# x loaded half a batch earlier, summed in step 0 and squared in steps 4 and 5; the two transfers of the sums' trip two steps apart

## The chip, the core and the metric

The kernel runs on one core of a Trainium2 chip. A core has five engines that each run their own list of instructions and meet only through semaphores: TensorE (PE; its weight loads are shown as PEld), VectorE (DVE), ScalarE (ACT), GpSimd (POOL) and SyncE (SP), which here only issues transfers. 16 DMA engines carry the transfers. The metric is the time of one launch in microseconds (us) on the device, the median of several runs.

## The reference

For each of 32 images x (256 channels, 32 x 32 positions, f32) the reference computes, with c = 256 and n = 1024:

```python
g = x.reshape(b, w, h, 16 groups of the last axis)          # mean and variance over c, w and the group
z = (x - mean) / sqrt(var + 1e-5)
q, k, v = Wq z + bq, Wk z + bk, Wv z + bv                     # 1x1 convolutions
attention = softmax(q^T k + rel^T q, axis=-1)                 # n x n, rel = rel_h + rel_w
out = x + v attention^T
```

The group statistics are taken over all channels and all 32 rows of the picture, for 16 pairs of columns. So every partition of the core holds a part of each sum.

## The kernel before

An image is a batch `b`, and a batch is eight steps `s` = 0 to 7, one for each tile of 128 rows of the scores. Batch 0 is written out (`first_batch`), batches 1 to 28 run in a loop of two batches (`pair`), and batches 29, 30 ("late", which prepares no batch after the next) and 31 ("last") are written out again. f32 products are made of three products each: every matrix is split into a `_hi` part (rounded, by ScalarE) and a `_lo` part (the rest, by VectorE or POOL).

In step `s` of batch `b` the engines do this, each in its own fixed order:

- TensorE: `score_tile(b, s)` (12 matmuls of 512 columns, L421), `value_product` (12 matmuls, L443 to L445; a quarter of the product for one half of the rows, the second half in steps 2 to 5, the first in steps 6, 7 and in 0, 1 of the next batch), and one chunk of `u` (6 matmuls, L387 to L389; steps 0, 1, 5, 6) or `v` (12 matmuls of 256 columns, L402 to L404; steps 2, 3, 4, 7). `value_product(b, 6)` starts a new sum in the tile `sums`, so it waits until `finish(b-1, 1)` has read the old one; `value_product(b, 2)` waits in the same way for `finish(b-1, 0)`.
- VectorE: `row_max` (L825), `turned_low` (pt_lo, L810), `invert` (L830), then what the step has besides, then `turn` (the 32 x 32 transpose, L820), then the reading of the step's `u` or `v` chunk (L788, L802). Besides: `finish(b-1, h)` in steps 1 and 5 (L836), `z_low` in step 4, and the statistics below.
- ScalarE: `turned_high` (pt_hi, L585), `exponent` (L592), `normalise` (L598), `stage_high` (u_hi or v_hi), and in steps 3 and 4 `z_high`.
- SP: `move_pair(b, m)` after every second `turn`, m = 0 to 3: four transfers of 256 KB that bring the transposed blocks into `pt_raw`. Pairs 0 and 1 are read by `turned_high` from step 5 of the same batch on, pairs 2 and 3 from step 1 of the next. Between them SP issues `store` and `load_resid` (512 KB each) and `load_front(b + 2)` (1 MB, x of the batch after the next) at the head of the batch. `load_front(nb)` waits until both halves of `z_lo` of batch nb - 2 are done, since they read the same buffer.
- POOL: `u_low`, `scale_z` of the next batch, `z_low` of its second half, `centre` of the batch after the next.

The statistics of a batch to come take two trips. For the mean, `sum_x` (VectorE, 128x2048, L705) and `turn_part` make per-partition sums; `fold` (ScalarE, L565) adds them over a quad and issues a transfer of 128 x 4 bytes to DRAM (`by_quad`, L568); `spread_out` (ScalarE) waits until that has landed and issues a second transfer that brings it to all partitions (`everywhere`, L573); `over_quads` (VectorE, L718) adds the four quads, and `centre` subtracts the mean (VectorE one half, L753, POOL the other, L985). For the variance, ScalarE squares the centred x (`square`, L530), and `sum_squares` (VectorE, L710), `turn_part`, `fold`, `spread_out` and `over_quads` follow in the same way. In a loop batch before:

| step | VectorE | ScalarE |
|---|---|---|
| 0 | sum_squares(b+1), turn_part | fold(b+1) of the variance |
| 1 | | spread_out(b+1) of the variance |
| 2 | over_quads(b+1) of the variance | |
| 3 | sum_x(b+2), turn_part | fold(b+2) of the mean |
| 4 | | spread_out(b+2) of the mean |
| 6 | over_quads(b+2) of the mean, centre | |
| 7 | | square(b+2), both halves |

Of the kernel before, what the change touches and what calls it, by code (L numbers as in the profile page):

```python
# [64 lines left out]
def attention_block(nc, x, w_q, b_q, w_k, w_v, b_v, rel_h, rel_w, out):  # L65
    B, C, W, H = x.shape
    N = W * H
    KC = C // P
# [17 lines left out]
    with ExitStack() as ctx:  # L86
# [165 lines left out]
        def _(sp):  # L252
# [23 lines left out]
            def batch(b, z, first=False, load=True):  # L276
                if load:
                    load_front(b + 2, z)
                move_pair(b, 0)
                if first:  # L280
                    for h in range(2):
                        sp.dma_start(resid[:, h], x_dram[0, :, :, h * HALF:(h + 1) * HALF]).then_inc(resid_in[h], 16)
                else:
                    store(b - 1, 0)
                move_pair(b, 1)
                if not first:
                    load_resid(b, 0)
                move_pair(b, 2)
                if not first:
                    store(b - 1, 1)  # L290
                move_pair(b, 3)
                if not first:
                    load_resid(b, 1)
# [16 lines left out]
            batch(B - 3, 1)  # L310
# [200 lines left out]
        def _(act):  # L511
# [108 lines left out]
            def first_batch():  # L620
                for s in range(STEPS):
                    exponent(0, s, True)
                    normalise(0, s)
                    stage_high(0, s, "first")
                    if s in (2, 3):
                        z_high(1, 1, s - 2, True)
                    if s >= 5:
                        turned_high(0, s)
                    if s == 5:
                        fold(2, 0)  # L630
                    if s == 6:
                        spread_out(2, 0)
                for k in range(KC):
                    square(2, 0, k)

            def batch(b, z, part_of="middle"):
                last = part_of == "last"
                for s in range(STEPS):
                    turned_high(b, s)
                    exponent(b, s, False)  # L640
                    normalise(b, s)
                    if last and s == 7:
                        turned_high(B, 0)
# [3 lines left out]
                    if s == 0 and not last:  # L647
                        fold(b + 1, 1)
                    if s == 1 and not last:
                        spread_out(b + 1, 1)  # L650
                    if s == 3 and part_of == "middle":
                        fold(b + 2, 0)
                    if s == 4 and part_of == "middle":
                        spread_out(b + 2, 0)
                    if s == 7 and part_of == "middle":
                        for k in range(KC):
                            square(b + 2, z, k)
# [22 lines left out]
        def _(dve):  # L680
# [180 lines left out]
            def first_batch():  # L861
                for s in range(STEPS):
# [22 lines left out]
                    if s == 5:  # L885
                        sum_x(2, 0)
                        turn_part(2, 0)
                    if s in (3, 6, 7):
                        turn(0, s, True)
                stage_read_out(0, 7, "first", ("v",))  # L890
                turned_low(0, 7)
                over_quads(2, 0, mean, mean_done)
                centre(0, 2, 0, 0, "first")

            def batch(b, z, part_of="middle"):
                last, further = part_of == "last", part_of == "middle"
                for s in range(STEPS):
# [3 lines left out]
                    if s == 0 and not last:  # L901
                        sum_squares(b + 1)
                        turn_part(b + 1, 1)
# [6 lines left out]
                    if s == 3 and further:  # L910
                        sum_x(b + 2, z)
                        turn_part(b + 2, 0)
                    if s == 6 and further:
                        over_quads(b + 2, 0, mean, mean_done)
                        centre(b, 2, z, 0, part_of)
                    turn(b, s, False)
# [51 lines left out]
        def _(pool):  # L968
# [42 lines left out]
            def batch(b, z, part_of="middle"):  # L1011
# [6 lines left out]
                if part_of != "last":  # L1018
                    if part_of != "first":
                        scale_z(b, 1, (z + 1) % 2, part_of)  # L1020
                    z_low(b + 1, (z + 1) % 2)
                    u_low(b + 1, 0)
                    u_low(b + 1, 1)
                if part_of in ("first", "middle"):
# [32 lines left out]
```

## Time and profile before

| | before |
|---|---|
| median of 3 runs | 1843.75 us (1839.12 to 1848.34) |
| the profiled execution, its own time | 1839.98 us |
| its span, first to last instruction | 1838.2 us |
| mean granted TensorE clock | 0.996 |
| busy: PE, PEld, DVE, ACT, POOL | 97%, 81%, 78%, 61%, 32% of the span |
| DMA: moved, mean | 240.04 MB, 131 GB/s |

The busy share of an engine is an average over the whole span. Matmuls overlap in the pipeline (one lasts 0.39 us, the next starts 0.23 us later), so TensorE shows no idle time until it has run dry; a stall is a little longer than the idle time that is shown for it. In a timeline, what stands in brackets behind an instruction is the time its engine sat idle before it, and who ended that.

### The profile page before, as it was taken

What the parts mean: (1) busy time and instruction counts of PE and PEld (TensorE: products, weight loads), DVE (VectorE), ACT (ScalarE), POOL (GpSimd) and SP (SyncE); (2) the same over time, 40 slices, a digit from 0 to 9 for tenths busy, and PEclk for the clock granted to TensorE, in tenths of its full rate; (3) what the DMA queues carried; (4) which work ended last, traced back from release to release, by engine and by line L of the source; (5) the groups of instructions that cost most, each with busy time, mean ns of one, the idle gap of its engine ahead of it and who ended that gap; (6) DMA issues with size and microseconds to landing.
All of it is one profiled execution on the core that took longest, in us unless ns stands there. A gap on an engine that the chain in (4) does not pass through costs nothing.

```text
span 1838.2 us, 25203 instructions
## 1 busy us (share of the span) xinstructions
PE 1786.0 (97%) x8548; PEld 1496.4 (81%) x8548; DVE 1426.2 (78%) x1712; ACT 1121.4 (61%) x1529; POOL 585.7 (32%) x292
## 2 busy tenths in 40 slices
PE   7899999999999999999999999999999999999999
PEld 6788887778878788887887888888888887888888
DVE  6787777877878788787877877787877778877866
ACT  3666665656656566566665666666665665666654
POOL 4233332333323333233332333332333332333310
PEclk9999999999999999999999999999999999999999
DMA  3455556555565456555555555556545545555545
GB/s 105 128 131 132 128 133 144 116 130 128 130 144 137 112 132 142 144 127 110 142 132 140 132 121 142 128 130 156 127 111 138 148 129 132 130 133 129 130 113 127
DMA packets 138359, 240.04 MB, mean 131 GB/s; under 512 B 23648, under 2 KB 32096, under 8 KB 138336
## 3 DMA queue, kind: packets, MB, share of 16 engines
q1 hardware_dynamic: 119968, 235.19, 52.2%
q10 hardware_dynamic: 18368, 4.56, 1.7%
q8 instruction: 13, 0.21, 0.0%
q14 instruction: 10, 0.08, 0.0%
HBM read 71.90 MB, written 33.59 MB: 57 GB/s over the span
## 4 chain that ended last, share of the span: by engine, by line
DMA 28%; DVE 26%; PE 19%; ACT 12%; issue 10%; SPq 3%; DVEq 0%; POOL 0%; ACTq 0%; POOLq 0%
DMA by_quad<-folded 12%; DMA pt_raw<-blocks 10%; PE scores L421 7%; DVE pt_lo L810 7%; DMA everywhere<-by_quad 6%; ACT pt_hi L585 5%; DVE part L705 3%; SPq L265 3%; DVE part L710 3%; DVE u_sum L788 3%; DVE blocks L820 3%; PE sums L443 2%; PE sums L444 2%; PE sums L445 2%; ACT probs L592 2%
## 5 line engine op out<-in xcount | busy, mean ns | idle before, releaser
L810 DVE TENSOR_TENSOR pt_lo<-pt_raw,pt_hi 128x1024 fp32r<-128x1024 f32 x252 | 320.9, 1274 | 249.8 <-ACT pt_hi L585 249.8
L1008 POOL TENSOR_TENSOR u_lo<-u_sum,u_hi 128x512 fp32r<-128x512 f32 x126 | 162.7, 1292 | 842.6 <-ACT u_hi L552 842.6
L443 PE MATMUL sums<-pt_hi,v_hi 128*128 128x512 f32 x1008 | 397.5, 394 | 33.0 <-DVE resid L836 28.1
L444 PE MATMUL sums<-pt_lo,v_hi 128*128 128x512 f32 x1008 | 394.8, 392 | 0.0
L445 PE MATMUL sums<-pt_hi,v_lo 128*128 128x512 f32 x1008 | 394.7, 392 | 0.0
L585 ACT ACTIVATE pt_hi<-pt_raw 128x1024 fp32r<-128x1024 f32 x252 | 265.3, 1053 | 196.8 <-DMA pt_raw<-blocks 108.8
L592 ACT ACTIVATE probs<-scores,neg_max 128x1024 f32<-128x1024 f32 x256 | 283.0, 1105 | 123.0 <-DVE neg_max L825 121.5
L820 DVE STREAM_TRANSPOSE blocks<-probs 128x1024 f32<-128x1024 f32 x256 | 315.8, 1234 | 54.0 <-ACT probs L598 50.0
L598 ACT ACTIVATE probs<-probs,row_inv 128x1024 f32<-128x1024 f32 x256 | 295.2, 1153 | 80.9 <-DVE row_inv L830 80.9
L825 DVE TENSOR_REDUCE neg_max<-scores 128x1 f32<-128x1024 f32 x256 | 309.6, 1209 | 22.4 <-PE scores L421 22.3
L421 PE MATMUL scores<-z_hi,u_hi 128*128 128x512 f32 x1024 | 317.6, 391 | 3.0 <-DVE z_lo L769 3.0
L421 PE MATMUL scores<-z_lo,u_hi 128*128 128x512 f32 x1024 | 316.2, 390 | 0.0
L421 PE MATMUL scores<-z_hi,u_lo 128*128 128x512 f32 x1024 | 315.8, 390 | 0.0
L443 PEld LDWEIGHTS sums<-pt_hi,v_hi 128*128 128x128 f32 x1008 | 190.5, 189 | 83.9 <-issue 43.2
L552 ACT ACTIVATE u_hi<-u_sum 128x512 fp32r<-128x512 f32 x128 | 80.9, 632 | 275.6 <-DVE u_sum L788 275.6
L421 PEld LDWEIGHTS scores<-z_lo,u_hi 128*128 128x128 f32 x1024 | 192.3, 188 | 41.5
L421 PEld LDWEIGHTS scores<-z_hi,u_lo 128*128 128x128 f32 x1024 | 192.2, 188 | 40.9
L445 PEld LDWEIGHTS sums<-pt_hi,v_lo 128*128 128x128 f32 x1008 | 190.7, 189 | 40.2
L444 PEld LDWEIGHTS sums<-pt_lo,v_hi 128*128 128x128 f32 x1008 | 190.7, 189 | 38.8
L421 PEld LDWEIGHTS scores<-z_hi,u_hi 128*128 128x128 f32 x1024 | 184.0, 189 | 34.3 <-DVE z_lo L769 3.6
L997 POOL TENSOR_TENSOR front<-front,rstd 128x1024 f32<-128x1024 f32 x62 | 156.9, 2550 | 2.4
L404 PE MATMUL stage<-wvt_hi,z_lo 128*128 128x256 f32 x512 | 144.9, 283 | 0.0
(81 smaller groups left out, 2213.5 us busy)
## 6 DMA issues: line engine op xcount, KB each, us to landing
pt_raw<-blocks SPq DMA_DIRECT2D x512, 256.0 KB, 4.8
resid<-in_x SPq DMA_DIRECT2D x64, 512.0 KB, 5.9
out<-resid SPq DMA_DIRECT2D x63, 512.0 KB, 5.2
front<-in_x SPq DMA_DIRECT2D x30, 1024.0 KB, 8.0
everywhere<-by_quad ACTq DMA_DIRECT2D x60, 64.0 KB, 4.5
front<-in_x SPq DMA_DIRECT2D x4, 512.0 KB, 5.0
by_quad<-folded ACTq DMA_DIRECT2D x60, 0.5 KB, 8.3
out<-resid SPq DMA_DIRECT2D x4, 128.0 KB, 2.0
```

Source lines behind the costliest of these rows:

```text
L421: mm = pe.matmul(dst[n], w[:, k, i], m[:, z, k, n * HALF:(n + 1) * HALF], start=(k == 0 and w is u_hi and m is z_hi), stop=(k == KC - 1 an ...
L443: pe.matmul(sums[:, c, :], v_hi[:, t, w], pt_hi[:, slot, j, :], start=(t == 0), stop=False)
L444: pe.matmul(sums[:, c, :], v_hi[:, t, w], pt_lo[:, slot, j, :], start=False, stop=False)
L445: mm = pe.matmul(sums[:, c, :], v_lo[:, t, w], pt_hi[:, slot, j, :], start=False, stop=(t == T - 1))
L585: act.activation(pt_hi[:, slot].rearrange("p t (m c) -> p t m c", c=2 * Q32), of_tiles(pt_raw[:, h], 2 * quarter), ACT.Copy).then_inc(pt_h ...
L592: act.activation(probs[:, s % 2, :].rearrange("p (q t r) -> p q t r", q=QUADS, r=Q32), scores[s % 2][:].rearrange("p (t r q) -> p q t r", ...
L598: act.activation(probs[:, s % 2, :], probs[:, s % 2, :], ACT.Copy, scale=row_inv[:, s % 2:s % 2 + 1]).then_inc(normed, 1)
L810: dve.tensor_tensor(lo, of_tiles(pt_raw[:, h], 2 * quarter), hi.bitcast(F32), ALU.subtract).then_inc(pt_lo_done, 1)
L820: dve.transpose(blocks[:, slot, :, :, at], probs[:, s % 2, :].rearrange("p (q t r) -> p q t r", q=QUADS, r=Q32)).then_inc(turned, 1)
L825: dve.tensor_reduce(neg_max[:, s % 2:s % 2 + 1], scores[s % 2][:], AX.X, ALU.max, negate=True).then_inc(max_done, 1)
L997: pool.tensor_tensor(f, f, over_positions(rstd[:]), ALU.mult).then_inc(z_scaled[k], 1)
L1008: pool.tensor_tensor(u_lo[:, m, at], u_sum[:, c % 2, :], u_hi[:, m, at].bitcast(F32), ALU.subtract).then_inc(u_ready, 1)
```

## The change

x of batch b + 3 is loaded behind `load_resid(b, 0)`, after pair 1 of batch b, instead of at the head of batch b + 1. In a loop batch `sum_x(b+2)` stands in step 0, `fold` of the mean in step 0, its `spread_out` in step 2, `over_quads` and `centre` in step 3, the squares in steps 4 and 5, `sum_squares(b+2)` in step 6, `fold` of the variance at the end of step 7, and its `spread_out` in step 1 of the next batch, where `over_quads` of the variance stays in step 2. `spread_out` now stands ahead of `stage_high`. POOL's `centre` moves from the end of the batch to between `scale_z` and `z_low`. The first batch is rearranged to match. No instruction is added or taken away.

```diff
@@ -274,8 +274,8 @@
                 sp.dma_start(resid[:, h], x_dram[b, :, :, h * HALF:(h + 1) * HALF]).then_inc(resid_in[h], 16)
 
             def batch(b, z, first=False, load=True):
-                if load:
-                    load_front(b + 2, z)
+                if first:
+                    load_front(2, 0)
                 move_pair(b, 0)
                 if first:
                     for h in range(2):
@@ -285,6 +285,8 @@
                 move_pair(b, 1)
                 if not first:
                     load_resid(b, 0)
+                if load:
+                    load_front(b + 3, (z + 1) % 2)
                 move_pair(b, 2)
                 if not first:
                     store(b - 1, 1)
@@ -307,7 +309,7 @@
             with sp.Fori(0, B // 2 - 2) as pair:
                 batch(pair * 2 + 1, 1)
                 batch(pair * 2 + 2, 0)
-            batch(B - 3, 1)
+            batch(B - 3, 1, load=False)
             batch(B - 2, 0, load=False)
             batch(B - 1, 1, load=False)
             store(B - 1, 0)
@@ -626,12 +628,13 @@
                         z_high(1, 1, s - 2, True)
                     if s >= 5:
                         turned_high(0, s)
-                    if s == 5:
+                    if s == 3:
                         fold(2, 0)
-                    if s == 6:
+                    if s == 4:
                         spread_out(2, 0)
                 for k in range(KC):
                     square(2, 0, k)
+                fold(2, 1)
 
             def batch(b, z, part_of="middle"):
                 last = part_of == "last"
@@ -639,22 +642,21 @@
                     turned_high(b, s)
                     exponent(b, s, False)
                     normalise(b, s)
+                    if s == 1 and not last:
+                        spread_out(b + 1, 1)
+                    if s == 2 and part_of == "middle":
+                        spread_out(b + 2, 0)
                     if last and s == 7:
                         turned_high(B, 0)
                     stage_high(b, s, part_of)
                     if s in (3, 4) and not last:
                         z_high(b + 1, (z + 1) % 2, s - 3, False)
-                    if s == 0 and not last:
-                        fold(b + 1, 1)
-                    if s == 1 and not last:
-                        spread_out(b + 1, 1)
-                    if s == 3 and part_of == "middle":
+                    if s == 0 and part_of == "middle":
                         fold(b + 2, 0)
-                    if s == 4 and part_of == "middle":
-                        spread_out(b + 2, 0)
+                    if s in (4, 5) and part_of == "middle":
+                        square(b + 2, z, s - 4)
                     if s == 7 and part_of == "middle":
-                        for k in range(KC):
-                            square(b + 2, z, k)
+                        fold(b + 2, 1)
 
             prepare()
             prepare_high(0)
@@ -882,15 +884,18 @@
                         prepare_low(1, wvt_lo, wvt_hi, sums[:, 0, :])
                     if s == 4:
                         z_low(1, 1, 0)
-                    if s == 5:
+                    if s == 2:
                         sum_x(2, 0)
                         turn_part(2, 0)
+                    if s == 6:
+                        over_quads(2, 0, mean, mean_done)
+                        centre(0, 2, 0, 0, "first")
                     if s in (3, 6, 7):
                         turn(0, s, True)
                 stage_read_out(0, 7, "first", ("v",))
                 turned_low(0, 7)
-                over_quads(2, 0, mean, mean_done)
-                centre(0, 2, 0, 0, "first")
+                sum_squares(2)
+                turn_part(2, 1)
 
             def batch(b, z, part_of="middle"):
                 last, further = part_of == "last", part_of == "middle"
@@ -898,9 +903,9 @@
                     row_max(b, s)
                     turned_low(b, s)
                     invert(b, s)
-                    if s == 0 and not last:
-                        sum_squares(b + 1)
-                        turn_part(b + 1, 1)
+                    if s == 0 and further:
+                        sum_x(b + 2, z)
+                        turn_part(b + 2, 0)
                     if s in (1, 5):
                         finish(b - 1, s // 4)
                     if s == 2 and not last:
@@ -908,11 +913,11 @@
                     if s == 4 and not last:
                         z_low(b + 1, (z + 1) % 2, 0)
                     if s == 3 and further:
-                        sum_x(b + 2, z)
-                        turn_part(b + 2, 0)
-                    if s == 6 and further:
                         over_quads(b + 2, 0, mean, mean_done)
                         centre(b, 2, z, 0, part_of)
+                    if s == 6 and further:
+                        sum_squares(b + 2)
+                        turn_part(b + 2, 1)
                     turn(b, s, False)
                     if last and s == 7:
                         turned_low(B, 0)
@@ -1018,10 +1023,12 @@
                 if part_of != "last":
                     if part_of != "first":
                         scale_z(b, 1, (z + 1) % 2, part_of)
+                    if part_of == "middle":
+                        centre(b, 2, z, part_of)
                     z_low(b + 1, (z + 1) % 2)
                     u_low(b + 1, 0)
                     u_low(b + 1, 1)
-                if part_of in ("first", "middle"):
+                if part_of == "first":
                     centre(b, 2, z, part_of)
 
             prepare()
```

## Rows read from the trace of the kernel before

**Rows 1.** Busy by stretch: us, then PE, PEld, DVE, ACT, POOL busy (count), clock, DMA.

```profile
1474.50:1532.00 57.50, 55.10 (x265) 45.88 (x263) 43.97 (x53) 34.99 (x48) 18.61 (x9) 1.00 0.55 130
...
1532.00:1587.00 55.00, 55.00 (x265) 46.48 (x266) 44.69 (x53) 35.00 (x48) 18.63 (x9) 1.00 0.54 136
```

**Rows 2.** Waits of TensorE from 100 to 1800 us: total, times, longest.

```profile
PE sums L443 <- DVE resid L836: 26.0, 16, 2.3
```

**Rows 3.** Timeline of TensorE: start, length, instruction, idle before and its end.

```profile
1410.86 0.39 PE L443 MATMUL sums<-pt_hi,v_hi 128*128 128x512 f32 x1
...
1413.58 0.39 PE L387 MATMUL stage<-z_hi,at_hi 128*128 128x512 f32 x1
...
1418.88 0.47 PE L443 MATMUL sums<-pt_hi,v_hi 128*128 128x512 f32 x1 [1.06 <-DVE resid L836]
```

**Rows 4.** Timeline of VectorE: finishes of batches 2, 29, 30, and a wait in 30.

```profile
171.48 1.39 DVE L836 SCALAR_TENSOR_TENSOR resid<-sums,bv_sb,resid 128x512 f32<-128x512 f32 x2
...
1697.82 1.39 DVE L836 SCALAR_TENSOR_TENSOR resid<-sums,bv_sb,resid 128x512 f32<-128x512 f32 x2
...
1747.63 1.23 DVE L825 TENSOR_REDUCE neg_max<-scores 128x1 f32<-128x1024 f32 x1 [1.13 <-PE scores L421]
...
1750.42 1.41 DVE L836 SCALAR_TENSOR_TENSOR resid<-sums,bv_sb,resid 128x512 f32<-128x512 f32 x2
```

**Rows 5.** Waits of ScalarE and VectorE over the whole run.

```profile
ACT pt_hi L585 <- DMA pt_raw<-blocks: 108.8, 30, 5.1
...
ACT pt_hi L585 <- DMA by_quad<-folded: 45.6, 23, 3.3
...
DVE var_eps L718 <- DMA everywhere<-by_quad: 48.2, 30, 2.4
```

**Rows 6.** Timeline of ScalarE, batches 12 and 13.

```profile
739.23 1.06 ACT L585 ACTIVATE pt_hi<-pt_raw 128x1024 fp32r<-128x1024 f32 x1 [5.11 <-DMA pt_raw<-blocks]
...
765.77 1.06 ACT L585 ACTIVATE pt_hi<-pt_raw 128x1024 fp32r<-128x1024 f32 x1 [0.62 <-ACT spill L565]
...
774.14 1.06 ACT L585 ACTIVATE pt_hi<-pt_raw 128x1024 fp32r<-128x1024 f32 x1 [2.18 <-DMA by_quad<-folded]
...
783.17 1.16 ACT L598 ACTIVATE probs<-probs,row_inv 128x1024 f32<-128x1024 f32 x1 [0.23 <-DVE row_inv L830]
...
794.88 1.06 ACT L585 ACTIVATE pt_hi<-pt_raw 128x1024 fp32r<-128x1024 f32 x1 [2.37 <-DMA pt_raw<-blocks]
```

**Rows 7.** Timeline of VectorE, batches 12 and 13.

```profile
755.41 1.25 DVE L820 STREAM_TRANSPOSE blocks<-probs 128x1024 f32<-128x1024 f32 x1 [1.22 <-ACT probs L598]
...
758.74 1.23 DVE L810 TENSOR_TENSOR pt_lo<-pt_raw,pt_hi 128x1024 fp32r<-128x1024 f32 x1 [0.37 <-ACT pt_hi L585]
...
778.57 0.28 DVE L718 TENSOR_REDUCE var_eps<-everywhere 128x16 f32<-128x64 f32 x1 [2.04 <-DMA everywhere<-by_quad]
...
783.09 2.29 DVE L705 TENSOR_REDUCE part<-front 128x16 f32<-128x2048 f32 x1
...
785.54 1.20 DVE L820 STREAM_TRANSPOSE blocks<-probs 128x1024 f32<-128x1024 f32 x1
```

**Rows 8.** Transfers of pair 1 of batch 13, issued at 786.8 to 789.3 us.

```profile
DMA to landing us min/median/max: 5.4/5.5/5.8
```

**Rows 9.** Transfers of pair 1 of batch 6, issued at 387.9 to 390.4 us.

```profile
DMA to landing us min/median/max: 8.1/8.7/9.2
```

**Rows 10.** Transfers of pair 1 of batch 30, issued at 1739.6 to 1742.3 us.

```profile
DMA to landing us min/median/max: 3.5/4.1/4.6
```

**Rows 11.** Transfers of pair 3 of batch 12, issued at 756.7 to 759.2 us.

```profile
DMA to landing us min/median/max: 3.7/4.7/5.2
```

**Rows 12.** DMA issues of the page: count, size, median us to landing.

```profile
everywhere<-by_quad ACTq DMA_DIRECT2D x60, 64.0 KB, 4.5
...
by_quad<-folded ACTq DMA_DIRECT2D x60, 0.5 KB, 8.3
```

**Rows 13.** Timeline of POOL, batch 13.

```profile
792.59 2.39 POOL L1001 TENSOR_TENSOR z_lo<-front,z_hi 128x1024 fp32r<-128x1024 f32 x1 [5.62 <-ACT z_hi L543]
```

## The prediction

> **What bounds the kernel now.** I began with the busy time of each engine over single batches of the loop. From 1532 to 1587 us the matmuls fill 55.00 of 55.00 us; in the stretch before they fill 55.10 of 57.50 [rows 1]. So one batch needs about 54.8 us of TensorE (265 matmuls are recorded in 55.0 us, a batch has 264), and the rest is stall. The timeline of TensorE gives the same floor: the twelve matmuls of one value product start from 1410.86 to 1413.58, 227 ns apart; 216 such matmuls and 48 of half the width, at about half that spacing, come to some 54.5 us [rows 3]. Where the stall sits is told by the waits of TensorE: 26.0 us in 16 pieces, at L443 for `resid` of L836 [rows 2]. That is `value_product(b, 6)`, which may not overwrite `sums` before `finish(b-1, 1)` has read it in step 5; in the timeline it is the gap of 1.06 us at 1418.88 [rows 3].
>
> The finishes are therefore the clock of the chain. From 171.48 (batch 2) to 1697.82 (batch 29) there are 27 batches: 56.53 us each [rows 4]. The chain is VectorE and ScalarE handing one row tile to and fro, and it is 1.73 us per batch longer than what TensorE needs. What makes it long, from the waits of the two engines: ScalarE's `pt_hi` waits 108.8 us in 30 pieces for the moved blocks and 45.6 us for `by_quad`, VectorE's `var_eps` 48.2 us in 30 pieces for `everywhere` [rows 5].
>
> **Why the blocks are late in step 5.** `turn(b, 3)` ends at 786.74 in batch 13 (785.54 + 1.20, [rows 7]); the four transfers of pair 1 follow, and `pt_hi` of step 5 starts at 794.88, 8.14 us later, after a wait of 2.37 [rows 6]. In batch 12 that wait is 5.11 [rows 6], so there the blocks come some 10.9 us after the turn. One transfer of pair 1 lands in 5.4 to 5.8 us in batch 13 [rows 8], in 8.1 to 9.2 in batch 6 [rows 9]; pair 3 lands in 3.7 to 5.2 [rows 11], and pair 1 of batch 30, where no sums go out in step 3, in 3.5 to 4.6 [rows 10]. So what slows pair 1 is most likely the 4-byte transfer `by_quad<-folded`, which `fold` of step 3 issues just ahead of it.
>
> **The change part by part**, as us of the chain in one batch (plus: longer).
> - Trip, ScalarE: `spread_out` no longer stands one step behind `fold`. Its `by_quad` lands in 8.3 us at the median [rows 12]; two steps are 14 (56.53/8 each). The wait (2.18 in batch 13 [rows 6], 45.6/30 = 1.5 on the mean [rows 5]) goes: -1.5.
> - Trip, VectorE: `var_eps` waits 2.04 before 778.57 [rows 7], 48.2/30 = 1.6 on the mean [rows 5]. The normalise (1.16, [rows 6]) runs beside it, so 0.6 to 1.0 of it holds the turn: -0.8.
> - Step 3: `sum_x` (2.29 from 783.09) and its turn hold the transpose until 785.54 [rows 7], though the normalise ended at 784.33 (783.17 + 1.16, [rows 6]): 1.2. In its place come `over_quads` and `centre`, about as long as the normalise beside them (+0.1): -1.1. `sum_x` itself takes the place of `sum_squares` in step 0, the same 2.3 us: nothing.
> - Pair 1 no longer flies beside `by_quad`. If it then lands as pair 3 does now, the slowest piece gains 0.6 us in a batch like 13 and some 3.4 in one like 12; bounds of the mean 1.0 to 2.6, because with a square added in step 4 ScalarE is itself ready only some 6.8 us after the turn (794.88 - 2.37 + 1.05, [rows 6]): -1.6.
> - Squares: two leave step 7, where VectorE waits 0.37 for `pt_hi` behind them [rows 7]: -0.3. The one in step 4 goes into the wait for pair 1 (+1.05 if that cover were gone). The one in step 5 stands between `u_high` and the next `pt_hi`, on the chain: +1.0.
> - Step 6: `sum_squares` and its turn (2.45 us, as `sum_x` in step 3) replace `over_quads` and `centre`: +1.1.
> - `fold` of the variance in step 7 stands where the squares stood, and is shorter: nothing. But its `by_quad` now goes out just ahead of pair 3. Who waits for that is `pt_hi` of step 1. `turn(b, 7)` ends at 756.66 (755.41 + 1.25, [rows 7]) and that `pt_hi` starts at 765.77 [rows 6], 9.1 us later. A pair that comes after 8.1 us costs nothing, one after 10.9 costs 1.75; one like batch 6 some 2.6. Half of each of the first two: +0.9.
> - `load_front` in step 5: it waits on SP for the last `z_lo` of POOL, which ends at 794.98 (792.59 + 2.39, [rows 13]). Behind it in the queue stands pair 2, which needs `turn(b, 5)`, two steps or some 13 us after the 786.74 of `turn(b, 3)`, so near 800: five us of margin. 1 MB then shares the engines with pair 2, which nobody needs before step 1 of the next batch: nothing, up to +0.5. POOL's `centre` of half a batch moves into the 5.62 us in which POOL waits for `z_hi` [rows 13]; `z_low` over as many elements takes 2.39, so it fits: nothing.
> - The mean's `everywhere` (4.5 us, [rows 12]) leaves after the normalise of step 2 and is read after `invert(b, 3)`, a step less a normalise later, some 5.5 us (7.1 - 1.16, and the issue): nothing, +0.4 for a late one.
> - First batch: its trip stays one step apart, so a stall of the kind of [rows 6] stays there, once: 0 to 3 us in all.
>
> Taken off: 1.5 + 0.8 + 1.1 + 1.6 + 0.3 = 5.3 (4.3 to 6.8). Added: 1.0 + 1.1 + 0.9 = 3.0 (1.7 to 4.7). Net -2.3 (from +0.4 to -5.1): the chain would take 54.2 us, under the 54.8 of TensorE, which becomes the bound.
>
> A second way to the same: from the finish at 1697.82 to that at 1750.42 the chain took 52.6 us, in a batch with neither `sum_x` nor a trip beside pair 1, and VectorE even waited 1.13 us for TensorE in it [rows 4]. The new loop has about 2 us more than that batch (step 6 and step 5, less its own waits for the trip) and perhaps 0.9 for pair 3: at most some 54.7.
>
> The Trainium skill ("Perfetto Trace Analysis", section "Identifying the Most-Contended Engine") holds that busy matmul time is no good measure of headroom and that weight-load time is. Weight loads are 46.48 of the 55.00 us here [rows 1]; by that rule the floor would lie near 46.5 and the chain would set the time, 28 x 0.6 = 17 us less than I forecast for the loop. The trace speaks against it: the starts are 227 ns apart [rows 3] in stretches in which nothing is waited for, so I give it no chance of its own.
>
> **Rivals.**
> 1. Part of the gain goes into the new wait at step 1 or into late transfers. For it: the margin under TensorE is only 0.6 us per batch, and the landings scatter. If pair 3 came in every batch like pair 1 of batch 6 (wait 2.6), the net would be 0.6 and the time 1840 - 28 x 0.6 = 1823. I give 1813 to 1834.
> 2. The trip isn't hidden: the mean's `everywhere`, behind the four transfers of pair 0 and a store of 512 KB, comes late for `over_quads` in step 3, just ahead of the turn that starts pair 1. From a landing of 5.5 us each further us costs 28. At 8 us (what `by_quad` takes) the net is nothing: 1834 to 1853. Against it: its median is 4.5 beside such traffic already.
> 3. Slower: the collision at step 7 is worse than that at step 3 was. Each us of wait at step 1 beyond 0.9 takes 28 us back; the gain of 2.3 is gone at a wait of 3.2, and 0.5% is lost at 3.5, that is blocks 12.6 us after the turn. Batch 6 comes to about 11.8. At 13.5 us: 1840 + 28 x 1.2 = 1874. Against it: no row shows that much.
>
> **How the numbers follow.** If every stall of the loop goes, 28 batches (2 to 29) give back 1.73 each, 48 us; the waits at L443 name 26.0 of them [rows 2], and each stall also drains the matmul pipeline before it shows. I take 45. Of this I leave a fifth, 9 us, for the first batches that catch up and for late landings: 36 us off the profiled execution, 1839.98 us (span 1838.2): 1804 us. That execution is 3.8 us under the median of 1843.75 and inside the runs (1839.12 to 1848.34); a median that stood as far above its profile would be 1808. Forecast: 1795 to 1813, chance 0.55. Rival 1: 0.23. Rival 2: 0.13. Rival 3: 0.09. The range, with rival 1 in it: 1793 to 1834. About 0.5% is what a measurement of this kernel can tell from no change; faster by more than that is the forecast and rival 1, 0.78; within it 0.13; slower 0.09.
>
> **What would show it.** In the profile after: TensorE's waits at L443 for `resid` down from 26 us to under 8; ScalarE's waits for `by_quad` and VectorE's for `everywhere` to under 10 us each; pair 1 landing in about 5 us, pair 3 in 5.4 or more; `neg_max` waiting for `scores` in most batches, the sign that TensorE leads. The prediction is wrong if finishes still come 56 us apart, if L443 waits in step 2 rather than step 6 (rival 3), or if `mean` has taken over the wait of `var_eps` (rival 2).

## The result, and the profile after

The changed kernel takes 1826.57 us (median of 4 runs, 1825.58 to 1829.03) where the kernel before takes 1844.93 (4 runs, 1839.12 to 1848.34): a ratio of 0.9906, 95% interval 0.9878 to 0.9934. It is faster, inside the range forecast, but by 18 us instead of some 36 to 40. The profiled execution took 1826.06 us, its span 1824.2, which is 14.0 less than before.

First the waits of the kernel after (total us, times, longest):

```profile
ACT pt_hi L587 <- DMA pt_raw<-blocks: 37.4, 22, 2.6
PE sums L445 <- DVE resid L838: 23.5, 23, 2.0
DVE neg_max L827 <- PE scores L423: 12.0, 13, 1.4
ACT probs L594 <- DMA by_quad<-folded: 5.6, 1, 5.6
DVE var_eps L720 <- DMA everywhere<-by_quad: 0.2, 1, 0.2
```

The trip is hidden, as forecast: against [rows 5], the 45.6 us for `by_quad` are gone but for one wait of the first batch, the 48.2 us for `everywhere` are 0.2. `pt_hi` waits 37.4 us for the blocks instead of 108.8, and all 22 waits are in step 1, for pair 3. `neg_max` waits for `scores` 13 times, not in most batches: TensorE doesn't lead. But TensorE still waits 23.5 us for `resid`, now in 23 pieces (before, from 100 to 1800 us: 26.0 in 16 [rows 2]). The finishes of batches 2 and 29, which answer to the first two of [rows 4], from VectorE's timeline:

```profile
174.03 1.39 DVE L838 SCALAR_TENSOR_TENSOR resid<-sums,bv_sb,resid 128x512 f32<-128x512 f32 x2
...
1682.97 1.39 DVE L838 SCALAR_TENSOR_TENSOR resid<-sums,bv_sb,resid 128x512 f32<-128x512 f32 x2
```

Between the two lie 27 batches, 55.89 us each: 0.64 less than the 56.53 before, and 1.1 above TensorE's 54.8. The loop gave back 27 x 0.64 = 17 us; the first finish came 4 us later than before (90.14 against 86.17).

Where the stall sits now, from the timelines of ScalarE (the first two rows) and TensorE, about 1150 us:

```profile
1138.29 0.33 ACTq L570 DMA_DIRECT2D by_quad<-folded  x1
...
1149.20 1.06 ACT L587 ACTIVATE pt_hi<-pt_raw 128x1024 fp32r<-128x1024 f32 x1 [2.06 <-DMA pt_raw<-blocks]
```

```profile
1153.10 0.49 PE L445 MATMUL sums<-pt_hi,v_hi 128*128 128x512 f32 x1 [1.39 <-DVE resid L838]
```

The first row is the variance's `by_quad`, which leaves 0.6 us ahead of pair 3 (issued from 1138.88). `pt_hi` of step 1 then waits 2.06 us for pair 3, `finish(b-1, 0)` is late, and TensorE stands in step 2: the sign that the prediction gave for its third rival. The landings of one pair 3 (issued from 1027.1 us) and of the pair 1 that follows (from 1056.8):

```profile
DMA to landing us min/median/max: 5.1/6.3/7.6
...
DMA to landing us min/median/max: 3.6/4.7/4.9
```

Pair 1 is clean over the loop, as forecast (medians of 4.5 to 4.8 us, unlike [rows 8, 9]), and pair 3 has taken its place: medians of 5.3 to 8.6 us, single transfers up to 9.1, against 3.7 to 5.2 for the four in [rows 11].

That much was foreseen, at nearly its size. What wasn't is in step 3. VectorE, one batch, 1050 us:

```profile
1050.27 2.29 DVE L812 TENSOR_TENSOR pt_lo<-pt_raw,pt_hi 128x1024 fp32r<-128x1024 f32 x1
1052.48 0.15 DVE L832 RECIPROCAL row_inv<-row_sum 128x1 f32<-128x1 f32 x1
1052.55 0.24 DVE L720 TENSOR_REDUCE mean<-everywhere 128x16 f32<-128x64 f32 x1
1052.83 2.82 DVE L755 TENSOR_TENSOR front<-front,mean 128x1024 f32<-128x1024 f32 x1
1055.57 1.24 DVE L822 STREAM_TRANSPOSE blocks<-probs 128x1024 f32<-128x1024 f32 x1
```

and GpSimd beside it, the scaling of z (two operations in one row) and its half of the centring:

```profile
1049.32 5.24 POOL L1002 TENSOR_TENSOR front<-front,rstd 128x1024 f32<-128x1024 f32 x2
1054.52 3.15 POOL L990 TENSOR_TENSOR front<-front,mean 128x1024 f32<-128x1024 f32 x1
```

`pt_lo` takes 2.29 us, where it takes 1.2 alone, and `centre` 2.82 instead of 1.22. So it goes in 29 batches; in the trace before the change neither was ever slow (`centre` 1.2 in 32 of 32, no `pt_lo` above 1.5). VectorE is busy 76 us longer over the run (1502.2 against 1426.2). In the kernel before, the same scaling stood here, in batch 13, beside a `pt_lo` of 1.21 us that had started at 781.62 and the `sum_x` of [rows 7]:

```profile
781.90 5.07 POOL L997 TENSOR_TENSOR front<-front,rstd 128x1024 f32<-128x1024 f32 x2
```

The first operation of each pair by itself, before and after:

```profile
781.90 2.95 POOL L997 TENSOR_TENSOR front<-front,rstd 128x1024 f32<-128x1024 f32 x1
```

```profile
1049.32 2.15 POOL L1002 TENSOR_TENSOR front<-front,rstd 128x1024 f32<-128x1024 f32 x1
```

There GpSimd began 0.28 us after `pt_lo`; now it begins 0.95 us ahead of it, because `var_eps` no longer comes late: GpSimd follows `var_eps` by 3.3 us both times (778.57 to 781.90, 1046.03 to 1049.32), VectorE's `pt_lo` by 3.05 us then and by 4.24 now. So it goes in all 30 batches that scale here: before, GpSimd began 0.01 to 0.29 us after `pt_lo`; now it begins 0.66 to 0.95 us ahead. The two engines met in the kernel before as well, but there GpSimd was the later one and lost 0.8 us (2.95 against 2.15), which the chain didn't feel. The wait that the change took away had let VectorE begin first.

### The profile page after: what moved, and what is told of

The parts are those of the page before. It is cut to its first block, busy times and chain, and to the rows that moved or that the text cites. A ratio compares the mean times of both kernels' runs of the same rounds, so it can differ in the third digit from the quotient of the medians.

```text
span 1824.2 us, 25231 instructions
## 1 busy us (share of the span) xinstructions
PE 1781.5 (98%) x8548; PEld 1495.5 (82%) x8548; DVE 1502.2 (82%) x1712; ACT 1116.5 (61%) x1529; POOL 590.4 (32%) x292
## 4 chain that ended last, share of the span: by engine, by line
DVE 35%; PE 17%; ACT 17%; issue 13%; DMA 11%; SPq 6%; DVEq 1%; ACTq 0%
DVE pt_lo L812 12%; DMA pt_raw<-blocks 11%; ACT pt_hi L587 8%; PE scores L423 6%; SPq L265 6%; DVE blocks L822 4%; DVE resid L838 4%; ACT probs L600 4%; DVE part L712 3%; DVE u_sum L790 3%; ACT squares L532 3%; DVE neg_max L827 2%; PE sums L445 2%; DVE front L755 2%; PE sums L447 2%
## 5 line engine op out<-in xcount | busy, mean ns | idle before, releaser
L812 DVE TENSOR_TENSOR pt_lo<-pt_raw,pt_hi 128x1024 fp32r<-128x1024 f32 x252 | 354.8, 1408 | 180.9 <-ACT pt_hi L587 180.9
L445 PE MATMUL sums<-pt_hi,v_hi 128*128 128x512 f32 x1008 | 395.6, 392 | 23.8 <-DVE resid L838 23.5
L587 ACT ACTIVATE pt_hi<-pt_raw 128x1024 fp32r<-128x1024 f32 x252 | 264.9, 1051 | 91.5 <-DMA pt_raw<-blocks 37.4
L1002 POOL TENSOR_TENSOR front<-front,rstd 128x1024 f32<-128x1024 f32 x62 | 161.5, 2626 | 2.4
```

What stands on the lines that cost most here:

```text
L445: pe.matmul(sums[:, c, :], v_hi[:, t, w], pt_hi[:, slot, j, :], start=(t == 0), stop=False)
L587: act.activation(pt_hi[:, slot].rearrange("p t (m c) -> p t m c", c=2 * Q32), of_tiles(pt_raw[:, h], 2 * quarter), ACT.Copy).then_inc(pt_h ...
L812: dve.tensor_tensor(lo, of_tiles(pt_raw[:, h], 2 * quarter), hi.bitcast(F32), ALU.subtract).then_inc(pt_lo_done, 1)
L1002: pool.tensor_tensor(f, f, over_positions(rstd[:]), ALU.mult).then_inc(z_scaled[k], 1)
```

## The experiments

**Theory A**: in step 3 VectorE stands still while GpSimd works on `front`, and this is the larger part of the gain that is missing. **Theory P**: the missing part is pair 3 alone, and step 3 has room for what it lost. The chips differ, so kernels are compared on one chip: B (`a1`, `b1`, `a2`, `d1` and experiment 5), C (`c1`, `d2` and the first two runs of experiment 2), D (experiment 4 and the third run of experiment 2). The changed kernel as it stands was not run on chip B.

**1. Each suspect taken away, and both.** GpSimd's scaling cut to 2 of 32 rows, and its `centre` in the same way (`a1`), the fold moved (`b1`), both (`a2`):

```diff
-                    f = by_group(front[:, z, k, :])
-                    pool.tensor_tensor(f, f, over_positions(rstd[:]), ALU.mult).then_inc(z_scaled[k], 1)
+                    f, r = by_group(front[:, z, k, :]), over_positions(rstd[:])
+                    if part_of == "middle":
+                        f, r = f[:, 0:2], r[:, 0:2]
+                    pool.tensor_tensor(f, f, r, ALU.mult).then_inc(z_scaled[k], 1)
```

```diff
+                    if s == 6 and part_of == "middle":
+                        fold(b + 2, 1)
                     stage_high(b, s, part_of)
...
-                    if s == 7 and part_of == "middle":
-                        fold(b + 2, 1)
```

> In the loop batches GpSimd's scaling of both halves and its centring of one half work on 2 of 32 rows only, so z is left unscaled and half of it uncentred in most places; everything else is as in the changed kernel. Theory A (in step 3 VectorE's pt_lo and centre stand still while GpSimd works on front, and this is the larger part of what the forecast missed): VectorE's centre back from 2.82 to about 1.22 us and the pt_lo of step 3 from 2.29 to 1.21, the finishes 54.9 to 55.2 us apart instead of 55.9, the time 1800 to 1808. Theory P (the late landing of pair 3, beside the variance's by_quad, sets the pace alone and step 3 has room): the two operations get shorter as well, but the wait of pt_hi in step 1 and the stall of TensorE in step 2 stay as they are, the time 1818 to 1827.

> The fold of the variance goes out in step 6 ahead of u_hi, in ScalarE's wait for u_sum, instead of at the end of step 7, so that its by_quad has landed (7.5 us) about when pair 3 is issued. Both theories: pair 3 lands like pair 1 now (3.6 to 5.2 us in place of 5.1 to 9.1), the wait of pt_hi in step 1 falls from 37 us to under 10 in all. Theory P: the stalls in step 2 go with it, time 1798 to 1808. Theory A: VectorE is still late by the 2.7 us of step 3, time 1812 to 1822, the new stall behind step 5.

> Both edits at once: GpSimd works on 2 of 32 rows in its scaling and centring of the loop (the rest of z is left unscaled), and the variance's fold goes out in step 6. Theory A: 1796 to 1802, TensorE the bound, its waits for resid under 5 us. Theory P: as with the fold alone, within 4 us of it.

On chip B: `a1` 1801.2 us, `b1` 1804.8, `a2` 1795.8 (kernel before: 1882.6). `a1`'s groups of VectorE (busy, mean ns):

```profile
L812 DVE TENSOR_TENSOR pt_lo<-pt_raw,pt_hi 128x1024 fp32r<-128x1024 f32 x252 | 324.0, 1286 | 110.9 <-ACT pt_hi L587 110.9
L755 DVE TENSOR_TENSOR front<-front,mean 128x1024 f32<-128x1024 f32 x32 | 39.2, 1225 | 1.1
```

Both operations are back, and the finishes are 55.0 us apart, though pair 3 lands as late as in the changed kernel (5.4 to 10.0 us) and `pt_hi` waits 35.3 us for it. So theory P, that pair 3 alone sets the pace, is out. But `b1`, where pair 3 is clean and the contention is untouched (`centre` 2656 ns on the mean), comes within 4 us of `a1`: where theory P had it, and better than theory A's 1812 to 1822. Neither theory holds alone: with a floor only a little below the chain, taking away either delay is almost enough. `a2`, 9 us under `b1`, speaks against theory P once more and ends a shade under theory A's 1796 to 1802.

**2. The kernels as they stand, on other chips.** The kernel before had taken 1882.6 us on chip B, 2% more than where the change was timed.

> The changed kernel as it stands, on the chip of this batch of runs, because the kernel before was 2% slower on the chip of the first four experiments (1882.6 us) than where the change was timed (1844.9). Theories A and P say the same: if the slowness belongs to late landings around by_quad in the kernel before, which the change mostly removes, the changed kernel takes 1820 to 1835 us here as well; if the chip is slower as a whole, it takes 1855 to 1870.

> The kernel before, for a profile on this chip: where its time differs from 1839.98 us, the wait of pt_hi for by_quad, of var_eps for everywhere and the landing of pair 1 should differ (by_quad 8.3 us, pair 1 5.4 to 9.2 us in the first profile); if they don't and every matmul is slower instead, it is the chip's pace.

> The changed kernel as it stands, so that the three kernels beside it are compared with it on one chip: by now it has taken 1826.6 us on one chip and 1839.1 us on another, on which the kernel before took 1844.9 and 1879.0. If its time goes with the waits of pt_hi for pt_raw (37.4 us in all in the first, 54.2 us in the second), it lies between 1820 and 1845 us again.

On chip C the changed kernel takes 1839.1 us, between the two ranges expected, against 1879.0, ratio 0.9784 (0.9760 to 0.9807); on chip D 1830.6 against 1847.1, ratio 0.9910 (0.9876 to 0.9945). The waits of the kernel before on chip C:

```profile
ACT pt_hi L585 <- DMA pt_raw<-blocks: 126.0, 30, 6.4
ACT pt_hi L585 <- DMA by_quad<-folded: 64.0, 27, 3.4
DVE var_eps L718 <- DMA everywhere<-by_quad: 53.4, 30, 3.3
```

Against [rows 5] these are 17.2, 18.4 and 5.2 us more, 40.8 together; the span is 41.0 longer (1879.2 against 1838.2). For the changed kernel `pt_hi` waits 54.2 us instead of 37.4, 16.8 more, and the span is 16.4 longer (1840.6). These waits overlap in part, so that the sums fit to 1 us is no proof, but the landings agree: pair 1 of the kernel before has medians of 5.9 to 10.3 us on chip C, of 5.4 to 8.7 in the first profile. The chips differ in how late these transfers land, and the same change is worth 16 us on one and 40 on another.

**3. Only the order of the two engines changed.** One wait more for GpSimd:

```diff
                 for k in blocks:
+                    if k == 0 and part_of == "middle":
+                        pool.wait_ge(centred[0], b + 3)
                     pool.wait_ge(centred[k], b + ahead + 1)
```

> The changed kernel with one wait more: GpSimd begins the scaling of z only after VectorE's centre of the same step. If an operation of VectorE with two SBUF operands stands still only while one of GpSimd is under way (theory A's mechanism), centre and the pt_lo of step 3 are back at 1.22 us and the delay goes to the pt_lo and z_lo of step 4, beside GpSimd's later scaling and centring (one of them 1.6 to 2.9 us). The delay moves more than it goes: time 1805 to 1826. If centre is slow for another reason, its place on front or its new neighbours on VectorE, it stays at 2.8 us.

`centre` is 1.2 us in 32 of 32, the `pt_lo` of step 3 is back, and the `pt_lo` of step 4 takes 3.2 us in 29 batches. One of them, from VectorE's timeline, and GpSimd beside it:

```profile
1069.11 3.22 DVE L812 TENSOR_TENSOR pt_lo<-pt_raw,pt_hi 128x1024 fp32r<-128x1024 f32 x1 [0.85 <-ACT pt_hi L587]
```

```profile
1064.88 4.27 POOL L1004 TENSOR_TENSOR front<-front,rstd 128x1024 f32<-128x1024 f32 x2 [4.03 <-DVE front L755]
1069.10 2.15 POOL L990 TENSOR_TENSOR front<-front,mean 128x1024 f32<-128x1024 f32 x1
```

`pt_lo` began 0.01 us behind GpSimd's centring and ended at 1072.33, 1.08 us after it (1071.25). The scaling, undisturbed now, takes 4.27 instead of 5.24 us, the centring 2.15 instead of 3.15. So it is GpSimd being under way, and no property of `centre`, that costs the time. The kernel takes 1846.6 us on chip C, 7 more than the changed one there. That is a miss: 1805 to 1826 was expected by the time of a faster chip, and the upper end of that is what the changed kernel takes there (1826.6). The delay moved, and `z_hi` now waits 52.1 us for the late scaling.

**4. Scaling alone, and what slows pair 3**, on one chip with the changed kernel (D). `a3` cuts only the scaling, as in the first diff; `f1` only the number of words that the variance's fold sends:

```diff
-                act.dma_start(by_quad[v:v + 1, :].rearrange("a (p b) -> (a p) b", b=1), folded[:, v:v + 1]).then_inc(fold_out[v], 16)
+                n = 16 if v and not isinstance(nb, int) else P
+                act.dma_start(by_quad[v:v + 1, 0:n].rearrange("a (p b) -> (a p) b", b=1), folded[0:n, v:v + 1]).then_inc(fold_out[v], 16)
```

> The variance's fold in step 6, as before (1804.8 us on another chip), now beside the changed kernel. Theory P: what it saves is the wait of pt_hi in step 1, so 1800 to 1808 us whatever the chip, 15 to 40 us under the changed kernel.

> In the loop batches GpSimd scales 2 of 32 rows only, so that z is left unscaled elsewhere; its centring is whole, and begins some 5 us earlier, near VectorE's centre. Theory A: the pt_lo of step 3 is back at 1.21 us; VectorE's centre, which now begins together with GpSimd's centring on the same mean, takes 1.2 to 3.5 us; 1800 to 1822 us, and under the changed kernel on this chip by 5 to 25 us, less than with both shortened. Theory P: within 5 us of the changed kernel.

> From batch 1 on the fold of the variance writes 16 of its 128 words of 4 bytes to by_quad, at the same place in step 7; the other words keep the first batch's values, so the variance is wrong. If the 128 small writes are what slows pair 3, it lands in 3.6 to 5.3 us, the wait in step 1 goes and the time is that of the fold in step 6, within 6 us. If it is enough that ScalarE's queue sends anything just then, pair 3 stays at 5.3 to 9 us, and the time at that of the changed kernel.

Changed kernel 1830.6 us, `b1` 1806.0, `a3` 1798.3, `f1` 1806.3. With the scaling short, `centre` is 1.2 us in 32 of 32 although GpSimd's centring is beside it: in one batch VectorE begins at 1036.85, GpSimd at 1036.89, and now it is GpSimd that takes 3.20 us. That was better than the 1800 to 1822 expected. It also tells which work of GpSimd costs the time: the scaling, not the `centre` that the change moved. One pair 3 of `f1`, issued from 1018.1 us:

```profile
DMA to landing us min/median/max: 3.6/4.7/5.0
```

With 16 words at the same place, pair 3 is as clean as with the fold moved. It is the 128 writes of 4 bytes that slow the transfers of 256 KB beside them, not that ScalarE's queue sends something. The finishes of batches 2 and 29 on this chip, of the changed kernel and of `b1`:

```profile
172.70 1.39 DVE L838 SCALAR_TENSOR_TENSOR resid<-sums,bv_sb,resid 128x512 f32<-128x512 f32 x2
...
1685.27 1.39 DVE L838 SCALAR_TENSOR_TENSOR resid<-sums,bv_sb,resid 128x512 f32<-128x512 f32 x2
```

```profile
174.41 1.39 DVE L838 SCALAR_TENSOR_TENSOR resid<-sums,bv_sb,resid 128x512 f32<-128x512 f32 x2
...
1663.02 1.39 DVE L838 SCALAR_TENSOR_TENSOR resid<-sums,bv_sb,resid 128x512 f32<-128x512 f32 x2
```

They are 56.02 and 55.13 us apart: here pair 3 costs 0.89 us in a batch.

**5. The length of the chain itself.** The cures end at TensorE's floor or close to it, so what the contention costs could not be read from them. These four kernels need 7.3 us less of TensorE in a batch:

```diff
                         pe.matmul(sums[:, c, :], v_hi[:, t, w], pt_hi[:, slot, j, :], start=(t == 0), stop=False)
-                        pe.matmul(sums[:, c, :], v_hi[:, t, w], pt_lo[:, slot, j, :], start=False, stop=False)
-                        mm = pe.matmul(sums[:, c, :], v_lo[:, t, w], pt_hi[:, slot, j, :], start=False, stop=(t == T - 1))
+                        mm = pe.matmul(sums[:, c, :], v_hi[:, t, w], pt_lo[:, slot, j, :], start=False, stop=(t == T - 1))
```

> The kernel before without the third matmul of the value product (v_lo with pt_hi is left out in all batches, so the output lacks that term): TensorE needs 32 matmuls of 227 ns, 7.3 us, less in a batch, 47.5. If the finishes still come 56.0 to 56.6 us apart, the chain of VectorE and ScalarE alone sets the pace of the kernel before, as the prediction had it; if they come under 55.5, TensorE's stalls and the chain feed each other and the chain was taken too long.

> The changed kernel without the third matmul of the value product (v_lo with pt_hi is left out). By the prediction's sum the finishes would be 54.2 us apart; with the two terms as the traces show them (2.7 for the contention, 1.2 to 1.3 instead of 0.9 for pair 3) 55.3 to 57; if the chain is under 55, what was measured in the whole kernel (55.9) is stall by TensorE's order rather than the chain's length.

> The same, without the third matmul of the value product (v_lo with pt_hi is left out), with the variance's fold in step 6. The difference to the changed kernel so reduced is the whole term of pair 3: 0.9 by the prediction, 1.2 to 1.6 by the waits of step 1 in the traces.

> The same, without the third matmul of the value product (v_lo with pt_hi is left out), with the fold in step 6 and with GpSimd's scaling and centring on 2 of 32 rows (z is left unscaled elsewhere). The difference to the one with the fold alone is the term of the contention: 1.8 to 2.7 us if all of it lies on the chain, under 1 if ScalarE's waits for pair 1 in step 5 cover it. What is left, 51 to 53.5 us, is the chain as the prediction's other terms make it: 54.2 - 0.9 = 53.3.

The finishes of batches 2 and 29 in VectorE's timeline: the kernel before, the changed one, with the fold in step 6, and with GpSimd's work short as well.

```profile
176.20 1.39 DVE L835 SCALAR_TENSOR_TENSOR resid<-sums,bv_sb,resid 128x512 f32<-128x512 f32 x2
...
1735.40 1.39 DVE L835 SCALAR_TENSOR_TENSOR resid<-sums,bv_sb,resid 128x512 f32<-128x512 f32 x2
```

```profile
175.42 1.39 DVE L837 SCALAR_TENSOR_TENSOR resid<-sums,bv_sb,resid 128x512 f32<-128x512 f32 x2
...
1700.27 1.39 DVE L837 SCALAR_TENSOR_TENSOR resid<-sums,bv_sb,resid 128x512 f32<-128x512 f32 x2
```

```profile
171.79 1.39 DVE L837 SCALAR_TENSOR_TENSOR resid<-sums,bv_sb,resid 128x512 f32<-128x512 f32 x2
...
1661.89 1.39 DVE L837 SCALAR_TENSOR_TENSOR resid<-sums,bv_sb,resid 128x512 f32<-128x512 f32 x2
```

```profile
166.78 1.39 DVE L837 SCALAR_TENSOR_TENSOR resid<-sums,bv_sb,resid 128x512 f32<-128x512 f32 x2
...
1594.58 1.39 DVE L837 SCALAR_TENSOR_TENSOR resid<-sums,bv_sb,resid 128x512 f32<-128x512 f32 x2
```

Over 27 batches: 57.75, 56.48, 55.19 and 52.88 us; the times are 1872.9, 1835.8, 1797.9 and 1730.1 us (two runs each but for the first; those of the second lie 5.9 us apart, 0.2 in a batch). On chip B, then, the change is worth -1.27 us to the chain, pair 3 costs 1.29 and GpSimd's work 2.31 (the contention, and whatever else its shorter work gives back). The kernel before gains next to nothing from 7.3 us less of TensorE (1872.9 against 1881.9 us, ratio 0.9957, 0.9939 to 0.9975): its pace was the chain's, as the prediction had it. That the surplus over the expected 56.0 to 56.6 is the chip's is likely, as the kernel before is slower there, but no run shows it. The kernel with the fold in step 6 gains nothing in its loop either: its finishes were 55.11 us apart on this chip with TensorE's whole work.

TensorE isn't quite out of the way in these kernels. It waits more, and its granted clock is 0.963, 0.952, 0.969 and 0.975 on the mean, where it was 0.997 in the changed kernel. In the second of them, where it is lowest, VectorE and ScalarE wait for TensorE 27.3 us in all, in the third 7.6:

```profile
DVE neg_max L826 <- PE scores L423: 16.0, 17, 2.6
ACT pt_hi L586 <- PE sums L446: 11.3, 14, 0.9
```

So up to 0.7 of pair 3's 1.29 can be this; no run separates it.

**6. A kernel without both delays.** The fold in step 6, its spread in step 0 and `over_quads` in step 1; and GpSimd's work on `front` laid where VectorE has none of the kind, `u_low(b, 3)` ahead of it (`d1`; the diff shows GpSimd's part). In `d2` the first batch's spread comes one step later too.

```diff
+            def after_low(b, s):
+                pool.wait_ge(pt_lo_done, b * UNITS + s - 5 + 1)
...
                 for k in blocks:
+                    if part_of in ("middle", "late"):
+                        after_low(b, 2 + k)
+                    if k == 1 and part_of == "middle":
+                        pool.wait_ge(centred[0], b + 3)
...
+                    z_low(b + 1, (z + 1) % 2)
                     if part_of == "middle":
+                        after_low(b, 5)
                         centre(b, 2, z, part_of)
-                    z_low(b + 1, (z + 1) % 2)
```

> Whole work, in another order: the variance's fold in step 6, its spread in step 0 and over_quads in step 1; GpSimd scales half 0 only after the pt_lo of step 2, half 1 only after pt_lo and centre of step 3, and centres its half after pt_lo of step 5 behind z_lo. So no operation of GpSimd on front should lie beside one of VectorE that reads two SBUF operands. Theory A: centre and all pt_lo of steps 2 to 5 at about 1.25 us, finishes 54.9 to 55.2 us apart, time 1796 to 1806. Theory P: as the fold alone, within 4 us. If z_hi or the square of step 5 comes late because GpSimd's work now ends later, up to 1 us per batch is lost again: 1824.

> The kernel with GpSimd's work laid into VectorE's free stretches and the variance's fold in step 6, and in the first batch the mean's spread one step further from its fold (two steps). The wait of ScalarE for by_quad in the first batch (5.64 us) goes; by both theories 0 to 5 us faster than without it: 1790 to 1795 us.

`d1` takes 1794.8 us on chip B, a little under the 1796 to 1806 expected, `d2` 1794.0 on chip C, where the changed kernel takes 1839.1 and the one before 1879.0 (ratio 0.9545, 0.9522 to 0.9568). Two batches of `d2` by stretch (columns as in [rows 1]):

```profile
1191.60:1246.59 54.99, 54.99 (x268) 46.48 (x268) 45.78 (x53) 35.12 (x48) 16.97 (x9) 1.00 0.54 137
1246.59:1301.20 54.61, 54.61 (x265) 46.11 (x264) 45.14 (x53) 35.10 (x48) 16.96 (x9) 1.00 0.53 136
```

TensorE fills every microsecond: mean 54.80, the floor of the prediction; on chips B and C, where the kernel before loses 2%, that floor is all that is left. One expectation of `d1` failed without a price: `pt_lo` of step 2 takes 2.1 us in 29 batches, beside a `u_lo` of GpSimd that now begins just ahead of it. What the later spread in the first batch gave can't be told from the difference of chips.

## Why the prediction was right or wrong

- The bound before, the floor of 54.8 us and the chain ahead of it: right (54.80 in `d2`; experiment 5). That TensorE becomes the bound: wrong for the changed kernel (55.89), right once the delays are away.
- The trip on both engines: right, both waits are gone. Pair 1: right, 4.7 us at the median, and nothing waits for it.
- Pair 3 at step 1, put at +0.9: 0.89 on chip D, where both kernels take about what they took in the first measurement; up to 1.29 on chip B. The mechanism was right, also its sign in step 2, and so was the size: in the first profile about every second batch waits some 2 us and the others less or nothing.
- Step 3, put at -1.1, is the step that failed. `over_quads` and `centre` were costed as about as long as the normalise beside them (+0.1), by the 1.2 us that `centre` took where it stood, and `pt_lo` of step 3 has no term at all. They take 2.82 and 2.29 us, because GpSimd's `scale_z`, which the change didn't move and the sum doesn't name, now begins ahead of them. GpSimd's work was held against GpSimd's own idle time, not against what VectorE does at the same moment. The chain is some 2.3 us longer for it (2.31 on chip B). "POOL's `centre` moved: nothing" held: in `a3` it is whole, and VectorE's `centre` and `pt_lo` of step 3 take 1.2 us.
- The rest of the sum, -2.3 less the 0.9 of pair 3, is -3.2. Experiment 5 gives 52.88 - 57.75 = -4.9 for it on chip B, where the chain before was 1.2 us longer than in the profile predicted from. The remaining 0.5 lies within the bounds given.
- So -3.2 + 0.89 + 2.31 = 0.0 would follow for the profile predicted from, where -0.64 was measured. The 0.5 just named would be most of the difference; the 2.31 is another chip's, and how the rest divides on the first one wasn't measured.
- The first batch, 0 to 3 us: the first finish is 4 us later, `exponent` waiting 5.6 us for `by_quad`. A little over.
- Rival 3 was the right mechanism at a smaller price, rival 2 didn't occur: `over_quads` of the mean waits for nothing.
- The time was put at TensorE's floor plus 9 us. With either delay away, this comes true: 1798 to 1806 us.

The prediction missed a rule that bears on this. The Trainium skill ("SBUF — State Buffer", section "Who interferes with whom") says that a VectorE instruction with two SBUF inputs contends with a GpSimd instruction that reads SBUF, that what they share is an exclusive lock and the order of issue decides who blocks, and that tensor_reduce on trn2 never contends. The traces agree to a tenth of a microsecond: with 2.15 us for GpSimd alone, the first scaling ends at 1049.32 + 2.15 = 1051.47, and `pt_lo` 1.09 later (1052.56); the second ends at 1054.56 and `centre` 1.09 later (1055.65). With VectorE first it is the other way round: in the kernel before the scaling ends at 784.85, 2.02 after `pt_lo` (782.83), and in `a3` the centring at 1040.09, 2.02 after `centre` (1038.07). `sum_x`, a reduce, ran 2.29 us beside GpSimd's scaling in [rows 7], as long as it does with no such work beside it (81.92 in the trace after).

## What to carry to other kernels

Before a step is moved to where "there is room", list what every other engine does at that moment, not only what the moved step's own engine does; and for a wait that is taken away, ask what starts earlier behind it. A wait can be what settles which of two engines begins first. Where a floor lies close under the chain, terms can't be read from cures that all end on it; take work off the floor first, and the chain shows its length, but look whether the relieved engine's clock falls.

## What the runs showed of the hardware

- VectorE's operations on two SBUF tensors and GpSimd's on SBUF excluded each other whole: 1.2 us became 2.3 to 3.2, GpSimd's 2.15 became 3.15, and which of them waits was settled by who began first, even by 0.01 us (experiments 3 and 4).
- A transfer of 512 bytes in 128 words of 4 bytes slowed the four transfers of 256 KB issued behind it from medians of about 4.7 us to 5.3 to 8.6 (single ones to 9.1); with 16 words nothing was slowed (experiment 4). No run here shows where in the path it happens.
- Chips differ by 2% in a kernel whose chain waits for such transfers (1844.9 to 1882.6 us; the mean granted clock was 0.996 in its first profile and 0.989 on chip C) and hardly without these waits: the kernel with the fold in step 6 took 1804.8 us on chip B and 1806.0 on chip D, where the kernel before took 1882.6 and 1847.1. Why the landings differ stays open.
